# A graph and mixture-of-experts layer on one core: node blocks of unequal size, experts on four chunks

## The diff under test

The 25 node tiles were in five blocks of 5, each a chunk of its own. Now the blocks have 6, 5, 7, 4 and 3 node tiles, and the first two blocks make one chunk, so that the experts run on four chunks of 11, 7, 4 and 3 node tiles. By the formulas, MT goes from 17, 17, 17, 17, 17 (85 expert tiles) to 29, 21, 15, 13 (78), and READY from 22, 43, 64, 85 groups to 47, 76, 93. The routing of the first chunk has two blocks and two `unit` steps. The mix rows stand one behind each group instead of two. Eight expert tiles of a chunk are kept for the next chunk's routing (KEEP), and the others are spread evenly over the groups that are left. The fetches of eight node tiles stand at the start of TAIL, and further `fetch` and `back` steps behind the expert tiles in it.

```diff
-BT = 5
-NB = NT // BT
+BLOCKS = (6, 5, 7, 4, 3)
+NB = len(BLOCKS)
+TILE0 = [sum(BLOCKS[:b]) for b in range(NB + 1)]
+BT = max(BLOCKS)
...
-NCH = NB
-CHUNKS = tuple((b, 1) for b in range(NCH))
-MT = [(2 * TP * BT * nb + EX * (P - 1)) // P for _, nb in CHUNKS]
+CHUNKS = ((0, 2), (2, 1), (3, 1), (4, 1))
+NCH = len(CHUNKS)
+FIRST = [TILE0[b0] for b0, _ in CHUNKS] + [NT]
+COUNTED = [FIRST[c + 1] - FIRST[c] for c in range(NCH)]
+MT = [(2 * TP * n + EX * (P - 1)) // P for n in COUNTED]
...
-READY = tuple(NG * (b0 + nb) // NB + 2 for b0, nb in CHUNKS[:-1])
+READY = tuple(NG * t // NT + 2 for t in FIRST[1:NCH])
...
         for n in range(MIX_STEPS, G0):
-            PREFIX += [("group", n), mixrows.pop(0), mixrows.pop(0)]
+            PREFIX += [("group", n), mixrows.pop(0)]
 
         def routing(c):
-
-
-            return ([(("z", c), 1, 1), (("route", c, 0), 1, 1), (("unit", c), 1, 1), (("route", c, 1), 1, 1),
-                     (("route", c, 2), 1, 1), (("table", c), 1, 1)])
+            nb = CHUNKS[c][1]
+            out = [("z", c), ("route", c, 0)]
+            for st in range(nb):
+                out += [("unit", c, st), ("route", c, st + 1)]
+            return [(step, 1, 1) for step in out + [("route", c, nb + 1), ("table", c)]]
...
+        KEEP = 8
         EARLY = [("group", g) for g in range(G0, READY[0])]
         left = []
         for c in range(NCH - 1):
...
             EARLY += between(routing(c), g, left)
             EARLY += ahead(c, g, left)
             left = [("tile", n) for n in range(T0[c], T0[c + 1])]
-            while g:
-                EARLY += [g.pop(0), left.pop(0)]
+            now, turns = len(left) - KEEP, len(g)
+            for n in range(turns):
+                EARLY.append(g.pop(0))
+                for _ in range(now * (n + 1) // turns - now * n // turns):
+                    EARLY.append(left.pop(0))
...
-        at = 0
-        while mixrows:
-            at += 1
-            if EARLY[at - 1][0] == "group":
-                for _ in range(2 if EARLY[at - 1][1] < READY[0] else 1):
-                    EARLY.insert(at, mixrows.pop(0))
-                    at += 1
+        for g in range(G0, READY[0]):
+            if mixrows:
+                EARLY.insert(EARLY.index(("group", g)) + 1, mixrows.pop(0))
...
-        behind, fetched, added = TAIL.index(("table", NCH - 1)), 0, 0
-        for item in TAIL[behind:]:
-            behind += 1
-            if item[0] == "tile" and item[1] >= T0[chunk_of_node_tile(fetched) + 1] + 1 and fetched < CHUNKS[-1][0] * BT:
-                TAIL.insert(behind, ("fetch", fetched))
-                behind, fetched = behind + 1, fetched + 1
-                if fetched - added > 2:
-                    TAIL.insert(behind, ("back", added))
-                    behind, added = behind + 1, added + 1
+        for t in range(FR):
+            TAIL.insert(t, ("fetch", t))
+        at, fetched, added = TAIL.index(("table", NCH - 1)), FR, 0
+        for item in TAIL[at:]:
+            at += 1
+            for _ in range(2 if item[0] == "tile" else 0):
+                if added < fetched - 2:
+                    TAIL.insert(at, ("back", added))
+                    at, added = at + 1, added + 1
+                    if fetched < FIRST[NCH - 1] and item[1] >= T0[chunk_of_node_tile(fetched) + 1] + 1:
+                        TAIL.insert(at, ("fetch", fetched))
+                        at, fetched = at + 1, fetched + 1
```

More of the change, by code:

```diff
@@ L72, in build @@
         xn_rows = nc.dram_tensor("xn_rows", (N, D), F32, kind="Internal").ap()
-        u_rows = [nc.dram_tensor(f"u_rows{c}", (nb * BT * TP, D), F32, kind="Internal").ap() for c, (_, nb) in enumerate(CHUNKS)]
+        u_rows = [nc.dram_tensor(f"u_rows{c}", (n * TP, D), F32, kind="Internal").ap() for c, n in enumerate(COUNTED)]
         y_rows = [nc.dram_tensor(f"y_rows{c}", (MT[c] * P, D), F32, kind="Internal").ap() for c in range(NCH)]
@@ L169, in build @@
         macc = sb("macc", [TP, NT + NCH, EX], BF16)
-        pp = sb("pp", [TP, BT, EX])
+        pp = sb("pp", [TP, max(COUNTED), EX])
         ppm = sb("ppm", [TP, 2, BT, EX])
         posf = sb("posf", [TP, 2, NT])
[L173 to L177, removed]
+        tilei_all = sb("tilei", [TP, 2 * BT], I32)
+        tilef_all = sb("tilef", [TP, 2 * BT])
+        lanef_all = sb("lanef", [TP, 2 * BT])
+        tile_hot_all = sb("tile_hot", [TP, 2 * BT, max(MT)])
+        tile_val_all = sb("tile_val", [TP, 2 * BT, 2, max(MT)], BF16)
         tok_part = sb("tok_part", [P, max(MT)])
@@ L287, in build, with block_of, rows_of @@
         late_ready = sem("late_ready")
[L288 to L291, removed]
         SPLIT = ((0, 112), (112, TP))
+        def block_of(t):
+            return max(b for b in range(NB) if TILE0[b] <= t)
+        def rows_of(a, b):
+            return a[TILE0[b] * TP:TILE0[b + 1] * TP, :].rearrange("(p j) d -> p j d", j=BLOCKS[b])
@@ L294, in columns, with u_rows_of, u_at @@
+        def u_rows_of(c, b):
+            t = TILE0[b] - FIRST[c]
+            return u_rows[c].rearrange("(p j) d -> p j d", j=COUNTED[c])[:, t:t + BLOCKS[b], :]
+        def u_at(t):
+            b = block_of(t)
+            return U_SLOT[b % 2] + t - TILE0[b]
         def columns(a, t):
-            b, j = divmod(t, BT)
-            return a[:, b * BT * TP + j:(b + 1) * BT * TP:BT]
+            b = block_of(t)
+            return a[:, TILE0[b] * TP + t - TILE0[b]:TILE0[b + 1] * TP:BLOCKS[b]]
@@ L299, in column_pair @@
         def column_pair(a, t0, nt):
[L301 to L306, removed]
+            b = block_of(t0)
+            j = t0 - TILE0[b]
+            return a[:, :, TILE0[b] * TP:TILE0[b + 1] * TP].rearrange("q c (p j) -> q c j p", j=BLOCKS[b])[:, :, j:j + nt, :]
@@ L307, in build @@
+        PAIRS = [(t, min(2, TILE0[b + 1] - t)) for b in range(NB) for t in range(TILE0[b], TILE0[b + 1], 2)]
+        PAIR0 = [sum((n + 1) // 2 for n in BLOCKS[:b]) for b in range(NB + 1)]
+        ZG = [[(t, min(4, FIRST[c + 1] - t)) for t in range(FIRST[c], FIRST[c + 1], 4)] for c in range(NCH)]
         ZC = [sum(len(z) for z in ZG[:c]) for c in range(NCH + 1)]
         CONSTS = 12
-        TPAIRS = [(t, min(2, (b + 1) * BT - t)) for b in range(NB) for t in range(b * BT, (b + 1) * BT, 2)]
-        BP = len(TPAIRS) // NB
@@ L312, in build @@
-        UT, RANK, LOGIT, COUNT = 4, 4, 5, 5
+        UT, RANK, LOGIT, COUNT = 4, 5, 5, 5
+        RANK0, LIST0, COUNT0 = 256, 64, 448
         EPS_STEP = 2
-        MIN_TILES = [-(-2 * nb * BT * TP // P) for _, nb in CHUNKS]
-        LN_DVE = 3
+        MIN_TILES = [-(-2 * n * TP // P) for n in COUNTED]
+        LN_DVE = tuple(n // 2 + n % 2 for n in BLOCKS)
         GA, WA = 3, 3
@@ L375, in chunk_of_node_tile @@
         def chunk_of_node_tile(t):
-            return max(c for c in range(NCH) if CHUNKS[c][0] * BT <= t)
+            return max(c for c in range(NCH) if FIRST[c] <= t)
         def tiles(c):
@@ L701, in _ @@
                     act.wait_ge(var_ready, c + 1)
-                    act.activation(sd[:, 0, c * BT:(c + 1) * BT], veps[:, 0, c * BT:(c + 1) * BT], ACT.Sqrt).then_inc(sd_ready, 1)
+                    act.activation(sd[:, 0, TILE0[c]:TILE0[c + 1]], veps[:, 0, TILE0[c]:TILE0[c + 1]], ACT.Sqrt).then_inc(sd_ready, 1)
                 if c > 0:
                     act.wait_ge(shift_ready, c)
-                    for t in range((c - 1) * BT + LN_DVE, c * BT):
+                    for t in range(TILE0[c - 1] + LN_DVE[c - 1], TILE0[c]):
                         ins = act.activation(xn[:, t, :], xres[:, t, :], ACT.Identity, scale=rs[:, 0, t:t + 1], bias=shift[:, t:t + 1])
@@ L764, in route @@
                 if 1 <= st <= nb:
-                    for n in range((b - 1) * BP, b * BP):
+                    for n in range(PAIR0[b - 1], PAIR0[b]):
                         act.wait_ge(uT_psum, n + 1)
                         wait_from(act, logit_psum, n - 1)
-                        w = TPAIRS[n][1] * TP
+                        w = PAIRS[n][1] * TP
                         for i in range(KC):
@@ L826, in statistics @@
             def statistics(c):
-                ts = slice(c * BT, (c + 1) * BT)
+                ts = slice(TILE0[c], TILE0[c + 1])
                 dve.wait_ge(x_in[c], 32)
-                for t in range(c * BT, (c + 1) * BT):
+                for t in range(TILE0[c], TILE0[c + 1]):
                     ins = dve.bn_stats(st[:, t, :], xres[:, t, :])
                 link(ins)
-                for t in range(c * BT, (c + 1) * BT):
+                for t in range(TILE0[c], TILE0[c + 1]):
                     ins = dve.bn_aggr(mv[:, t, :], st[:, t, :])
@@ L843, in normalise @@
                                          op1=ALU.mult).then_inc(shift_ready, 1)
-                for t in range(c * BT, c * BT + LN_DVE):
+                for t in range(TILE0[c], TILE0[c] + LN_DVE[c]):
                     ins = dve.tensor_scalar(xn[:, t, :], xres[:, t, :], mv[:, t, 0:1], rs[:, 0, t:t + 1], ALU.subtract, ALU.mult)
```

(96 more changed lines are left out.)

87 lines of the change are left out of this document (41 added, 46 removed).

## The computation

```python
xn = layernorm(x)                                        # 3125 nodes x 256
# graph part: 53125 edges, sorted by their target dst
agg = segment_sum(edge_weight[:, None] * xn[src], dst)
gnn = relu(((1 + eps) * xn + agg) @ w1 + b1) @ w2 + b2
# linear attention over all nodes, 8 heads: reduces to one 256 x 256 matrix
x1 = x + gnn + mix(xn)
# experts: 8 of them, top 2 for each node, hidden 512
u = layernorm(x1)
un = u * gamma + beta
top_vals, top_idx = top_k(un @ Wr + br, 2)
w = softmax(top_vals)
y = sum over the 2 experts e of w_e * (gelu(un @ W1[e] + b1[e]) @ W2[e] + b2[e])
return x1 + y
```

## Baseline

| | before |
|---|---|
| time, median of 3 runs | 881.45 us (881.09 to 892.71) |
| profiled execution: time / span | 883.44 us / 881.6 us |
| busy PE / PEld / DVE / ACT / POOL | 711.5 / 642.5 / 365.2 / 186.6 / 527.9 us |
| mean granted TensorE clock | 0.829 |
| chain that ended last | PE 52%, POOL 16%, issue 13%, DMA 8%, DVE 6%, ACT 3% |
| moved by DMA | 142.10 MB, mean 161 GB/s |

### Profiler output for the unedited kernel

One profiled execution on the slowest core, in us unless ns is written; L12 is line 12 of the kernel. 1 busy time (PEld: TensorE's weight loads), 2 busy tenths in 40 slices (PEclk: granted clock), 3 DMA queues, 4 the chain that ended last, 5 costly groups with the idle time before them and its releaser, 6 DMA issues.

```text
span 881.6 us, 14988 instructions
## 1 busy us (share of the span) xinstructions
PE 711.5 (81%) x4295; PEld 642.5 (73%) x4296; DVE 365.2 (41%) x1354; ACT 186.6 (21%) x480; POOL 527.9 (60%) x576
## 2 busy tenths in 40 slices
PE   2799998976798986789998679999668998729960
PEld 2567897776787885788878678888668897618950
DVE  5512274355233346333326523344642332444544
ACT  2641000010112143012124011123301123513320
POOL 1066777766777754677764477775557730027764
PEclk9997689875699996589999569999657998859985
DMA  8372383345566534556744456753455651238974
GB/s 223 102 212 78 108 296 105 108 125 167 156 196 201 171 89 124 185 167 214 222 116 119 147 170 179 225 178 93 131 174 156 198 177 43 61 102 274 306 222 129
DMA packets 71817, 142.10 MB, mean 161 GB/s; under 512 B 13957, under 2 KB 33601, under 8 KB 71593
## 3 DMA queue, kind: packets, MB, share of 16 engines
q0 software_dynamic: 26448, 72.26, 28.8%
q1 hardware_dynamic: 32888, 57.53, 20.3%
q10 hardware_dynamic: 12384, 11.15, 3.7%
HBM read 120.14 MB, written 20.74 MB: 160 GB/s over the span
## 4 chain that ended last, share of the span: by engine, by line
PE 52%; POOL 16%; issue 13%; DMA 8%; DVE 6%; ACT 3%; SPq 0%; DVEq 0%; POOLq 0%; ACTq 0%
PE bank L1255 16%; POOL ring L619 14%; PE bank L1404 12%; PE bank L1391 9%; DMA ue<-u_rows,tok_all 5%; PE bank L1289 3%; PE bank L1297 3%; PE bank L1181 2%; POOL ue L650 2%; PE bank L1378 2%; PE bank L1184 1%; PE bank L1324 1%; DMA ring<-xn_rows,srct 1%; PE bank L1304 1%; PE bank L1315 1%
## 5 line engine op out<-in xcount | busy, mean ns | idle before, releaser
L619 POOL DMA_INDIRECT ring<-xn_rows,srct x416 | 395.8, 952 | 232.8 <-issue 126.4
L1255 PEld LDWEIGHTS bank<-onehot,ring 128*128 128x128 f32 x1664 | 254.3, 239 | 10.7 <-DMA ring<-xn_rows,srct 5.1
L1255 PE MATMUL bank<-onehot,ring 128*128 128x64 f32 x1664 | 254.2, 321 | 4.2 <-DMA ring<-xn_rows,srct 4.2
L905 DVE TENSOR_SCALAR onehot<-iotaP,rel,wt 128x64 f32<-128x64 f32 x416 | 105.1, 330 | 193.1 <-PE bank L1255 192.9
L796 ACT ACTIVATE hT<-bank,b1T 128x128 f32<-128x128 f32 x340 | 97.2, 368 | 398.9 <-PE bank L1391 363.0
L1404 PE MATMUL bank<-w2e,hT 128*128 x568 | 146.7, 404 | 18.3 <-issue 13.5
L1391 PE MATMUL bank<-xfTe,shared 128*128 128x128 f32 x1136 | 152.9, 292 | 2.4 <-DVE xfTe L1096 1.8
L1391 PEld LDWEIGHTS bank<-xfTe,shared 128*128 128x128 f32 x1136 | 144.4, 205 | 4.7 <-DVE xfTe L1096 2.9
L1404 PEld LDWEIGHTS bank<-w2e,hT 128*128 128x128 f32 x568 | 108.3, 201 | 39.2 <-issue 25.8
L650 POOL DMA_INDIRECT ue<-u_rows,tok_all x85 | 80.4, 946 | 92.5 <-DVE tok_all L1082 35.8
L1096 DVE TENSOR_SCALAR xfTe<-bank,gammaT,betaT 128x128 f32<-128x128 f32 x170 | 61.8, 404 | 114.0 <-PE bank L1378 114.0
(11 more groups left out here) (175 smaller groups left out, 469.6 us busy)
## 6 DMA issues: line engine op xcount, KB each, us to landing
shared<-in_W SPq DMA_DIRECT2D x71, 512.0 KB, 4.4
y_rows<-ye ACTq DMA_DIRECT2D x85, 128.0 KB
ring<-xn_rows,srct POOLq DMA_INDIRECT x416
w2e<-in_W SPq DMA_DIRECT2D x1, 4096.0 KB, 18.3
xres<-in_x SPq DMA_DIRECT2D x5, 560.0 KB
xn_rows<-shared SPq DMA_DIRECT2D x5, 560.0 KB
u_rows<-shared SPq DMA_DIRECT2D x5, 560.0 KB
out<-xres SPq DMA_DIRECT2D x25, 112.0 KB
```

What stands on the lines that cost most here:

```text
L619: pool.indirect_dma_start(out=msg[:, r * G + j, :], out_offset=None, in_=xn_rows, in_offset=bass.IndirectOffsetOnAxis(ap=at(j), axis=0)).t ...
L905: ins = dve.tensor_scalar(onehot[:, k % 2 * G + j, :], iotaP[0:LANES, 0:W], rel_flat[:, bass.ds(g * G + j, 1)], wt[:, bass.ds(g * G + j, 1 ...
L1255: ins = pe.matmul(bank[6 + b][:, c * 256:c * 256 + W], msg[:, r * G + j, c * P:(c + 1) * P], onehot[:, b * G + j, :], start=(j == 0), stop ...
```

## Timing with the edit

Slower: a run takes 4.8% more time than it did.

The changed kernel takes 923.3 us (median of 4 runs, 918.58 to 926.03), the kernel before 881.3 us: the ratio is 1.048, 95% interval 1.042 to 1.054. It is 42 us slower, where 26 us faster was forecast. The profiled execution has a span of 919.9 us.

A forecast was written before the change was run, and what follows sets the result against it. GpSimd's gathers and TensorE were taken to bound the group loop in turn. The last routing's start at 723 us plus 127 us behind it gave 850, plus 5 for a slower two-block chain: 855 us, range 836 to 876.

The forecast's parts named there:

- when the first routing starts: Group loop: the first routing waits for 47 groups instead of 22, so it starts at 292 us instead of 166.6 us.
- the number of tiles: Experts: four counts over 8 experts instead of five leave 66 used tiles, 21 us less TensorE time.
- half idle until then: TensorE in the group loop was to be half idle until the first routing at 292 us.
- the loop rebuilt with the pace of before: Group loop from the first routing on: stretches built from the old 140 us cycle; last routing starts at about 723 us.
- the routing of two blocks: First routing in the group loop, two blocks with 13 groups beside it: 85 us.
- the tail: Behind the last routing's start: 154 us falls to 127 us through fewer tiles, smaller routing and fewer final gathers.
- The other side: Idle TensorE time until 292 us is not won back: last routing near 745 us, kernel 873 us; within 2%, chance 0.31.

## Afterwards

### Why the prediction was wrong

Some words first. A group is one of the 104 steps of the graph part: four gathers of node rows by GpSimd, which TensorE sums. z is the first matrix step of a chunk's routing, an expert tile 128 tokens of one expert, a fetch the two gathers that bring back a node tile's expert results. The last z cuts the kernel in two: the loop over the groups ahead of it, the tail behind it.

**The main cause.** The kernel is 42 us slower because the last z comes 49 us later (777 instead of 727.5 us) and the part behind it gains only 11 us (143 instead of 154). Putting back one part of the change after the other splits the 49 us: 12 us come from merging the first two blocks (777 to 764 us when unmerged), 30 us from the unequal sizes (764 to 734.5 us with five blocks of 5), 7 us from the rest of the new order. Behind the last z, unequal sizes gain 31 us (175.6 to 144.3 us), but the new order of the fetches costs 22 us with equal blocks (153.5 us with the old order, 175.6 us with the new). In whole times, along the same path from the kernel before: equal blocks with the new order but the old fetches 891.6 us (12 more than the 880 us of the kernel before, measured beside it), with the new fetches 912.4 us (21 more), with unequal sizes 910.8 us (no more), with the first two blocks merged 923.3 us (12 more). The shares depend on the path: with the old fetches, sizes and merging together cost 18 us (891.6 to 909.8 us), and with the changed sizes the new fetches cost 13.5 us and not 21.

**Right: when the first routing starts, and the number of tiles.** The forecast had 292 us, from 5.0 us for each of 25 more groups; it was 289.6 us. Of 85 expert tiles 71 had been used, 66 of 78 were forecast and measured. TensorE was however not half idle until then: from 66 us on it was busy for 187 of 222.6 us, at a lower clock than before (0.67 against 0.80 up to the first z).

**Wrong: the loop rebuilt with the pace of before.** This is the step that failed. A pace taken from a kernel with 21 groups and 14 used tiles in each of three cycles was laid on cycles of 29, 17 and 11 groups. The forecast had 191, 138 and 102 us for the three, they took 229, 154 and 104 us, and the last z came at 777 instead of 723 us. GpSimd made 151 gathers in the first of them, 189 us at 1.25 us a gather, so a forecast of 191 us left it 2 us without work; it was without work for 40 us. In the kernel before GpSimd is near its limit for most of the loop (466 gathers, 582 of 661 us), and halving the second layer of the experts moved the last z by 0.5 us. The change breaks that balance in two ways. First, GpSimd's gathers waited longer for the buffers that TensorE's group matmuls free, and TensorE takes these groups in a fixed order with routing steps and expert tiles: 106.7 us instead of 66.4 us (84.4 us with equal blocks, 101.7 us with unequal ones unmerged, both with the new order). So the last gather for a group came 28 us later (734.3 instead of 706.0 us), though nine gathers fewer stood ahead of it. Second, behind that gather TensorE had seven expert tiles before the last z instead of three, and this stretch took 21 us more (42 instead of 21 us), with TensorE busy for 36 us of it. The unmerged kernel with unequal sizes has the seven tiles too (40 us), the one with equal blocks three (22 us). With half of the second layer the changed kernel's last two cycles shrank by 15 us (from 154 + 104 to 147 + 97), those of the kernel before not at all, so TensorE's load does hold back the late part of the loop. How the rest of GpSimd's wait divides between TensorE's load and the order of the list was not measured.

**Wrong by size: the routing of two blocks.** 85 us were given to it; 103 us pass from the first z to the first expert matmul, and GpSimd has nothing to do for 37 us. What merging costs the whole kernel is however 12 us, as unmerging showed. What holds this stretch is not settled: with two groups between its steps GpSimd's idle time halved there and came back behind it, with the second z still at 518.4 us; with half of the second layer the second z came 1 us earlier, at 517 us. So neither GpSimd's lack of groups there nor the experts' load sets it alone. The chain of routing steps, in which TensorE waits for VectorE in a fixed order (11 us for the token lists in this stretch), would do so, but it was only argued.

**Wrong: the tail.** It was forecast to shrink from 154 to 127 us, with GpSimd relieved by eight node tiles fetched early. It took 143 us. The forecast counted the gathers and not their place: two fetches behind each expert tile make five gathers, 6.25 us, for a tile that costs TensorE 3.7 us, and fetches that wait for VectorE stand in the same queue ahead of the last chunk's token rows. Gathering those rows first gave 8.6 us back (914.7 us); the old order as a whole gave 13.5 us (909.8 us), with 131.6 us behind the last z, near the 127 forecast. There the old order has a bound of its own: 61 gathers behind the last table take 76 us, and 48 of them are fetches, which do not get fewer with the last chunk's tiles.

**The other side.** The strongest way to no gain was named as TensorE time in the first 292 us that is not won back, because the tiles kept for the routings and those beside few groups all cost full TensorE time, with 745 us for the last z and 873 us in all. The late last z was right in kind, and in part in cause: the stretch behind GpSimd's last gather for a group, where TensorE has four expert tiles more, makes 21 of the 49 us. The 745 us were still 32 us too early, with nothing in them for GpSimd's longer wait ahead of that stretch, and the tail lost beside it. Taking 57 us of expert matmuls away gave 16.5 us back.

### What to carry to other kernels

Where one engine is near its limit over a whole loop, count its work and its idle time stretch by stretch, and ask of a change of tile sizes whether each stretch keeps the mix of work that keeps this engine fed: a pace measured on an even mix did not hold for an uneven one. Then look at what the other engine still has to do once this one is through, for there it sets the time. A gather put early in an in-order queue must have nothing behind it that is more urgent than what it waits for. And where work is moved into the tail, divide it by the steps that it stands between: it is the cost for each step, not the sum, that meets the other engine's pace.

### What the runs showed of the hardware

An indirect gather of 128 rows holds GpSimd for 0.95 us and 0.30 us more pass to the next, whether it takes rows of xn, tokens or results; in a few places of the tail the busy time is 1.1 to 1.2 us. While the buffers are free it is this rate, 1.25 us a gather, that GpSimd goes by: 177 gathers fill 221 of 222.6 us. The Trainium skill, DMA: Bandwidth & Descriptors, Specifications, gives about 1 us of first-byte latency for the GpSimd path against about 0.6 us for the sync and scalar path. No run here shows a first byte; from the issue of a gather of token rows to its landing the changed kernel's page has a median of 3.7 us.

TensorE's granted clock was 0.50 from 240 to 280 us in the changed kernel, and a group's matmuls took 3.7 instead of 1.9 us, at no cost that shows, since GpSimd needs 5.0 us a group:

```profile
240.00:260.00 20.00, 14.66 (x65) 13.91 (x66) 4.71 (x20) 0.00 (x0) 15.12 (x17) 0.50 0.36 105
```

That is the lower of the two levels, 1.2 of 2.4 GHz, which the Trainium skill, TensorE: Matmul & The Clock Gate, Part 1: The HAM clock gate, ties to how busy the engine was; the trace agrees, as it has 0.95 from 392.7 to 517 us and 1.00 from 620 to 640 us, where expert tiles run beside the groups. Work taken from TensorE was partly lost again: with half of the second layer 57 us of matmuls were gone, but TensorE's busy time fell by 36.5 us only (724.1 to 687.6 us), as its mean clock fell from 0.803 to 0.777 and a matmul of that layer took 429 instead of 405 ns.
